# Second attention in steps of two units with query quarters in four column groups, pair sums on GpSimd, low weight halves after it, expert loops written out

## The chip, the core and the metric

The kernel runs on one core of one Trainium2 chip. A core has five engines with an instruction queue each: TensorE (PE, matrix products into PSUM; PEld are its weight loads), VectorE (DVE), ScalarE (ACT), GpSimd (POOL) and SyncE (SP, which here only starts DMAs). They wait for one another through semaphores. The metric is the time of one execution in microseconds (us); lower is better.

## What is computed

A graph attention layer, then a transformer block with a mixture of experts, over 2048 tokens of width 256. The change touches the block's attention (8 heads of width 32, no mask) and the expert stage.

```python
q = (x @ Wq + bq).reshape(b, s, H, HD)            # k and v alike; H 8, HD 32, s 2048
scores = jnp.einsum('bqhd,bkhd->bhqk', q, k) / jnp.sqrt(jnp.float32(HD))
attn = jax.nn.softmax(scores, axis=-1)
o = jnp.einsum('bhqk,bkhd->bqhd', attn, v).reshape(b, s, d) @ Wo + bo
h = _layernorm(x + o, ln1_g, ln1_b)
probs = jax.nn.softmax(t @ gate_W + gate_b, axis=-1)
idx, gw = jnp.argmax(probs, axis=-1), jnp.max(probs, axis=-1)
hid = jax.nn.gelu(jnp.einsum('nd,edf->enf', t, W1) + b1[:, None, :])
out_all = jnp.einsum('enf,efd->end', hid, W2) + b2[:, None, :]   # each token takes its expert's row, times gw
```

## The kernel before

Everything is one program for each engine, written in the order of execution; semaphores carry the waits. It has stages one after the other: norm, projections and the masked attention of the graph layer (called G), the norm, projections and unmasked attention of the block (F), its output projection with residual and second norm, the gate and the routing, a scatter of the tokens into expert order in DRAM, and the expert products.

**Attention F.** PE makes the value projections (`project_values`, line 841, two products for the two halves of the width and one of a row of ones with the bias), ACT copies each tile out of PSUM and stores it in DRAM. SP loads a head's keys, queries and values again from DRAM. The softmax is taken with the exact row maximum: for each head PE first makes all 64 score blocks of 128 queries by 512 keys (`max_block`, 863, banks 6 and 7), and DVE takes each block's maximum (`block_max`, 1253). The maxima are transposed on PE, negated on DVE and written by DMA as one more row of the query operand, so that the scores of the second product come out reduced by them. Those go in units: one key tile (128) against one half of the queries (1024), in two banks (`scores`, 932), two units in flight. ACT exponentiates a unit (746) into a ring of four buffers. `values` (956) multiplies it with the values and with ones for the denominators: four f32 products of 32 columns each, for two query quarters, in PE's four column groups of one bank. A head is 32 units: 16 key tiles of the first query half, then 16 of the second. Beside head h's units, PE makes the maximum blocks of head h + 1, at most three a unit. The f16 operands hold a high and a low part in 96 or 97 rows, and each f16 product of 128 rows is written as four products of 32 columns (`by_columns`, 856). After each half, DVE takes the reciprocal of the denominators (1331) and multiplies (1334). Head 0's 64 blocks all stand ahead of its units, mixed with the last value projections.

**Expert weights.** GpSimd loads each chunk of W1 and W2 (32 of 128 x 1024 f32) into a ring of two buffers, rounds it to f16 (623) and subtracts for the low half (625): W1 from the end of the first attention on, W2 in the first heads of F. During the rest of F it has nothing to do.

**Second norm.** For each of 16 token tiles DVE adds the residual (1401, 1405), takes statistics (1186), and in halves of eight tiles normalises in two passes (1414, 1418). PE transposes the tiles for the gate (1086) and makes the logits (1077). Then DVE routes, and GpSimd scatters the tokens (643).

**Experts.** 23 tiles of 128 tokens, in pairs. PE, ACT, DVE and SP have a loop over the pairs with a register as counter; PE and DVE load the expert numbers of four tiles into registers at each turn.

Of the kernel before, what the change touches and what calls it, by code (L numbers as in the profile page):

```python
# [64 lines left out]
KB = 1024  # L65

# [12 lines left out]
def fused_graph_ffn(nc, x, adj, gW, fW, out):  # L79
    ctx = ExitStack()  # L80
    with ctx:
# [70 lines left out]
        identt = sb("identt", [P, P], BF16)  # L152
        ones = sb("ones", [P, P], F32)
# [78 lines left out]

        F = Names()
        F.masked, F.dim, F.chunks, F.scale, F.max_rows = False, 32, 2, 32 ** -0.5, 96
        F.max_steps = [j for j in range(4, UNITS) if j not in (T + 1, T + 2, T + 3)]
        F.jobs = T * NB + 2
        for A in (G, F):

            A.store_step = 16 * 2 * (P // A.dim)
            A.turned = 2 + A.masked + sum(len(max_units(A, j)) for j in range(TURN_NEXT + 1))  # L240
        F.d, F.s = scratch("ffn", 256), attention_sems("ffn")
        F.ka = [at(124 + 8 * i, [97, N], F16) for i in range(2)]
        F.qa = [at(128 + 8 * i, [97, N], F16) for i in range(2)]
        F.v = [at(140 + 2 * i, [P, T, 32], F32) for i in range(2)]
        F.p = at(144, [P, RING, GQ], F32)
        F.r = at(160, [P, BLOCK], F32)
        F.o = at(20, [P, 2, BLOCK], F32)
        F.row = [F.qa[i][96:97, :] for i in range(2)]
        F.ones_row = [F.ka[i][96:97, :] for i in range(2)]
        F.oT = [at(kb, [P, N], F32) for kb in (124, 194)]  # L250
        F.loads, F.rests, F.early = 4, 1, 7
        F.bank, F.banks, F.extra = 4, 4, 0
# [49 lines left out]
        s_w_split = sem("expert_weights_split")  # L302
        s_hsum = sem("attention_residual")
# [54 lines left out]
        def _(sp):  # L358
# [61 lines left out]

            def load_rest(A, h, p, second=True, values=True):
# [4 lines left out]
                if values:  # L426
                    sp.dma_start(A.v[p], A.d.v[:, :, bass.ds(h * A.dim, A.dim)]).then_inc(A.s.rest[p], 16)
# [23 lines left out]
            def attention(A):  # L451
                for i in range(2):
                    sp.wait_ge(A.s.qk_stored[i], A.store_step * A.chunks)
                for h in range(2):
                    if A is G and h == 0:
# [7 lines left out]
                if A is F:  # L463
                    load_gate_vectors()
                if A is F:
                    sp.wait_ge(A.s.drained, TURN_UNIT + 1)
                    row_half(A, 0, 0)

# [25 lines left out]
                if not A.masked:  # L494
                    sp.wait_ge(s_w_split, 2 * 4 * EXPERTS)
# [5 lines left out]
                if not A.masked:  # L501
                    sp.wait_ge(A.s.pv, i * (2 * UNITS) + (RING + UNITS))
# [4 lines left out]
                for qp in range(2):  # L507
                    store_group(A, i, 1, qp, last=True)

# [8 lines left out]
            attention(F)  # L518
# [12 lines left out]
            with sp.Fori(0, TILE_PAIRS - 1) as i:  # L531
# [8 lines left out]
        def _(pool):  # L540
            pool.memset(ident[:, :], 0.0).then_inc(s_const, 1)
            pool.memset(ones[:, :], 1.0).then_inc(s_const, 1)
            for s in (G.s, F.s):

                pool.sem_inc(s.exp, SCORE_SLOTS)
                pool.sem_inc(s.pv, RING)
                pool.sem_inc(s.summed, SUMS)
                pool.sem_inc(s.tail, 1)
                pool.sem_inc(s.evac, 2)
                pool.sem_inc(s.row_in[1], 16)  # L550
                pool.sem_inc(s.o_stored[0], 32)
                pool.sem_inc(s.o_stored[1], 32)
# [55 lines left out]
            def split_weights(first, src, hi, lo, width):  # L608

                for c in range(2 * EXPERTS):  # L610
                    n = first + c
                    if n >= 2:
                        pool.wait_ge(s_w_split, 2 * (n - 1))
                    pool.dma_start(w_in[:, n % 2, :].rearrange("p (a b) -> p a b", b=width), src(c))\
                        .then_inc(s_w_in[n % 2], 16)
# [967 lines left out]
```

## Time and profile before

| | us |
|---|---|
| three timed runs | 1699.69, 1698.51, 1698.14 |
| their median | 1698.51 |
| the profiled execution | 1698.11 |
| its span, first instruction to last | 1696.4 |
| PE busy in the span | 1519.5 (90%) |
| DVE, ACT, GpSimd busy | 1074.4, 934.9, 698.9 |
| mean granted clock of PE | 0.938 of full speed |

A timeline row gives start and length of instructions that follow on one another; `[0.31 <-DVE ...]` is the engine's idle time ahead of them and what ended it. Matmuls overlap: the distance of two starts tells more than a length. "issue" is time in which the engine waited for nothing that the profile shows. An engine's share of the span is a mean over stages with different limits, so the rows below are taken by stage.

### The profile page before, as it was taken

To read this page: it belongs to the slowest core of one execution; us is meant where nothing else is said; L and a number is where in the kernel's file an instruction comes from. 1 tells how busy PE (TensorE), PEld (TensorE's weight loads), DVE (VectorE), ACT (ScalarE), POOL (GpSimd) and SP (SyncE) were. 2 spreads that over 40 slices of the span, in tenths; PEclk is the share of its full clock that TensorE was granted. 3 is DMA by queue.
4 is the path that set the end of the run, shared out by engine and by line. 5 is a ranking of instruction groups with operands and counts; after the bars stand their busy time and mean duration, and the time that the engine had idled before them with its cause. 6 is when DMAs were issued, how large, how long until landed. Compare 5 with 4: busy or idle time off the path is not lost.

```text
span 1696.4 us, 34052 instructions
## 1 busy us (share of the span) xinstructions
PE 1519.5 (90%) x13071; PEld 682.8 (40%) x13072; DVE 1074.4 (63%) x2255; ACT 934.9 (55%) x1113; POOL 698.9 (41%) x398
## 2 busy tenths in 40 slices
PE   5588799999999999999889999999999998638996
PEld 2233344443444444335432233333333333527775
DVE  4366576767767776614535788788888855624553
ACT  2244688888888888893210355555555564113232
POOL 2000388878888887894570950000000000042333
PEclk9799899999999999999875799999999999569999
DMA  9933302021120202020572330110110110031110
GB/s 215 284 106 107 80 7 57 8 57 32 38 57 7 57 7 57 1 94 7 188 236 58 115 95 5 29 33 5 30 33 5 30 45 8 0 99 44 52 40 12
DMA packets 83577, 103.55 MB, mean 61 GB/s; under 512 B 50316, under 2 KB 61518, under 8 KB 82736
## 3 DMA queue, kind: packets, MB, share of 16 engines
q1 hardware_dynamic: 66112, 60.32, 13.8%
q0 software_dynamic: 10640, 34.53, 7.2%
q10 hardware_dynamic: 6688, 6.82, 1.2%
q8 instruction: 94, 1.54, 0.4%
q14 instruction: 43, 0.35, 0.1%
HBM read 74.78 MB, written 33.86 MB: 64 GB/s over the span
## 4 chain that ended last, share of the span: by engine, by line
PE 75%; DVE 11%; POOL 5%; issue 4%; DMA 3%; ACT 1%; SPq 1%; DVEq 0%; POOLq 0%; ACTq 0%
PE ps L859 29%; PE ps L967 23%; PE ps L837 5%; DVE amax L1264 4%; POOL arena L603 4%; PE ps L847 3%; PE ps L1140 2%; PE ps L1132 2%; PE ps L1051 2%; DVE arena L1331 2%; PE ps L1134 1%; PE ps L1133 1%; PE ps L1141 1%; PE ps L1142 1%; DMA arena<-arena 1%
## 5 line engine op out<-in xcount | busy, mean ns | idle before, releaser
L859 PE MATMUL ps<-arena 128*64 128x512 f16 (+3 forms) x7168 | 693.8, 390 | 38.9 <-DVE amax L1258 14.3
L746 ACT ACTIVATE arena<-ps 128x1024 f32<-128x1024 f32 x512 | 522.5, 1022 | 298.3 <-PE ps L859 292.4
L603 POOL TENSOR_TENSOR arena<-arena 128x1024 f32<-128x1024 f32 x208 | 491.8, 2364 | 265.3 <-ACT arena L746 238.8
L967 PE MATMUL ps<-arena 128*64 128x512 f32 (+1 forms) x2048 | 531.6, 597 | 10.5 <-ACT arena L746 10.2
L859 PEld LDWEIGHTS ps<-arena 128*64 128x64 f16 (+3 forms) x7168 | 276.9, 102 | 598.8 <-issue 231.4
L1258 DVE CUSTOM_DVE_ANT_0 arena<-ps,arena 128x512 bf16<-128x512 f32 x512 | 341.1, 691 | 90.9 <-PE ps L859 89.3
L1264 DVE TENSOR_REDUCE amax<-ps 128x1 f32<-128x512 f32 x512 | 331.5, 688 | 99.3 <-PE ps L859 97.2
L724 ACT ACTIVATE ps<-arena 128x1024 f32<-128x1024 uint8 x258 | 265.1, 1028 | 10.8 <-PE ps L909 2.7
L970 PE MATMUL ps<-arena,ones 128*32 128x512 f32 x1024 | 265.9, 597 | 0.0
L643 POOL DMA_INDIRECT sorted_tokens<-arena,slot_row x16 | 15.6, 978 | 490.4 <-DVE slot_row L1481 485.8
L967 PEld LDWEIGHTS ps<-arena 128*64 128x64 f32 (+1 forms) x2048 | 125.1, 123 | 115.3 <-ACT arena L746 35.2
L801 ACT ACTIVATE arena<-ps,b_tile 128x128 f32<-128x128 f32 x184 | 50.1, 383 | 120.0 <-PE ps L1134 120.0
L837 PE MATMUL ps<-arena 128*128 128x512 f32 x192 | 91.5, 631 | 17.7 <-DVE arena L1250 16.2
L1322 DVE RECIPROCAL arena<-ps 128x512 f32<-128x512 f32 x16 | 53.7, 3358 | 63.2 <-PE ps L990 63.2
L1132 PE MATMUL ps<-arena 128*128 128x128 f16 x368 | 78.1, 228 | 4.2 <-DVE arena L1531 1.2
L1134 PE MATMUL ps<-arena 128*128 128x128 f16 x368 | 80.0, 229 | 0.0
L1133 PE MATMUL ps<-arena 128*128 128x128 f16 x368 | 77.7, 225 | 0.0
L1331 DVE RECIPROCAL arena<-ps 64x512 f32<-64x512 f32 x16 | 53.8, 3360 | 34.3 <-PE ps L970 33.9
L659 POOL DMA_INDIRECT out<-arena,slot_meta x23 | 26.1, 1136 | 112.8 <-DVE arena L1531 112.8
L625 POOL TENSOR_TENSOR arena<-arena 128x1024 f16<-128x1024 f32 x32 | 68.1, 2127 | 2.6
L847 PE MATMUL ps<-arena 128*128 128x512 f32 (+1 forms) x128 | 60.7, 591 | 5.6 <-DMA arena<-ffn_q 3.0
L707 ACT ACTIVATE arena<-ps 128x512 f16<-128x512 f32 x32 | 19.0, 597 | 83.3 <-PE ps L837 63.1
(146 smaller groups left out, 1254.7 us busy)
## 6 DMA issues: line engine op xcount, KB each, us to landing
arena<-in_L_ffn_W POOLq DMA_DIRECT2D x32, 512.0 KB, 4.4
arena<-in_adj POOLq DMA_DIRECT2D x16, 512.0 KB, 20.3
arena<-gnn_q SPq DMA_DIRECT2D x21, 256.0 KB, 5.1
gnn_q<-arena SPq DMA_DIRECT2D x16, 256.0 KB, 6.8
gnn_k<-arena SPq DMA_DIRECT2D x16, 256.0 KB, 4.4
gnn_v<-arena ACTq DMA_DIRECT2D x16, 256.0 KB, 4.6
arena<-gnn_v SPq DMA_DIRECT2D x8, 512.0 KB, 5.9
arena<-gnn_k SPq DMA_DIRECT2D x7, 512.0 KB, 4.3
```

What stands on the lines that cost most here:

```text
L603: pool.tensor_tensor(total, first, A.p[:, n % RING, :], ALU.add).then_inc(A.s.summed, 1)
L724: nc.scalar.activation(ps[:, slot:slot + 2, :], mask_cols[:, kt, qp * GQ:(qp + 1) * GQ].rearrange("p (a b) -> p a b", a=2), ACT.Copy, scal ...
L746: nc.scalar.activation(A.p[:, n % RING, :].rearrange("p (a b) -> p a b", a=2), ps[:, slot:slot + 2, :], ACT.Exp, scale=A.scale).then_inc(A ...
L837: m = pe.matmul(ps[:, A.bank + j % A.banks, :], w[:, kc, c * P:(c + 1) * P], nT[:, kc, b * BLOCK:(b + 1) * BLOCK], start=kc == 0, stop=kc ...
L847: m = pe.matmul(bank, nT[:, kc, t * P:(t + 1) * P], A.wv[:, kc, :], start=kc == 0, stop=kc == KC - 1 and A is G)
L859: m = pe.matmul(bank[c:c + A.dim, :], weights[:, c:c + A.dim], moving, start=start, stop=stop, skip_group_check=onto)
L967: m = pe.matmul(acc[A.dim * half:A.dim * (half + 1), :], A.v[p][:, kt, :], pr, start=first_kt, stop=last_kt)
L970: m = pe.matmul(acc[64 + 32 * half:96 + 32 * half, :], ones[:, 0:32], pr, start=first_kt, stop=last_kt)
L1132: pe.matmul(bank, high, sTh[:, p, k, :], start=k == 0, stop=False)
L1134: m = pe.matmul(bank, low, sTh[:, p, k, :], start=False, stop=k == KC - 1)
L1258: nc.vector.tensor_tensor_reduce(out=A.junk[:, u % 2, :], in0=bank, in1=mask_rows[:, qt, mb * BLOCK:(mb + 1) * BLOCK], scale=1.0, scalar=- ...
L1264: nc.vector.tensor_reduce(amax[:, qt, mb:mb + 1], bank, AX.X, ALU.max)\
```

## The change

**Steps.** F gets functions of its own (`second_attention` on PE, DVE and SP, `second_exps` on ACT). Both query halves run in one step, the second five key tiles behind the first (`LAG`), through all heads without a break: 128 tiles, 133 steps. In a step PE makes one unit of scores for each half and, with one set of four products, the values of both units of the step before: the four query quarters are the four column groups of bank 4. The denominators leave that set. GpSimd adds the exponentials of two neighbouring key tiles (`add_pair`), and every second step PE multiplies ones with the sums of both halves into bank 5. The exp ring has six buffers instead of four.

**Maxima.** Four blocks stand in each step, one ahead of each of scores, values, scores and the rest. Of head 0, 32 blocks stand ahead of the first step and eight in each of the first four. The transposes come a few steps after their blocks.

**Copies.** ACT copies each half's values and denominators out of PSUM (four copies a head), DVE takes the reciprocal from SBUF in four parts of 128 columns, in four steps, and the product a step later. The value bias is added by DVE as it copies the projection out of PSUM, and all 16 projections stand ahead of the first maxima. Keys have three buffers instead of two.

**Weights.** W1 as before. The high halves of W2 are loaded by casting DMAs straight into place, one each eight steps, issued by GpSimd; the first two f32 chunks are loaded ahead. The 16 subtractions for the low halves stand behind the attention in GpSimd's queue.

**Loops.** The four expert loops become Python loops, so that their bodies stand in the program ten times.

On PE, one step. In order: `arena` are buffers in SBUF, `ps` is PSUM, `ones` the matrix of ones; L859 and L1035 are score products, L967 and L1081 those with the values, L970 and L1095 those with ones; `ffn_drained` counts maxima taken, `ffn_exp` exps, `ffn_summed` pair sums. Before, a unit in the middle of a head:

```order
L967 MATMUL ps<-arena 32x512 [waits ffn_exp]
L970 MATMUL ps<-arena,ones 32x512
L967 MATMUL ps<-arena 32x512
L970 MATMUL ps<-arena,ones 32x512
L859 MATMUL ps<-arena 32x512 [waits ffn_drained]
L859 MATMUL ps<-arena 32x512 x3
L859 MATMUL ps<-arena 32x512 [waits ffn_drained,ffn_exp]
L859 MATMUL ps<-arena 32x512 x11
L859 MATMUL ps<-arena 32x512 [waits ffn_drained]
L859 MATMUL ps<-arena 32x512 x3
```

After, the second part of a step with denominators:

```order
L1081 MATMUL ps<-arena 32x512 [waits ffn_exp]
L1081 MATMUL ps<-arena 32x512 x3
L1035 MATMUL ps<-arena 32x512 [waits ffn_drained]
L1035 MATMUL ps<-arena 32x512 x3
L1035 MATMUL ps<-arena 32x512 [waits ffn_exp]
L1035 MATMUL ps<-arena 32x512 x7
L1035 MATMUL ps<-arena 32x512 [waits ffn_drained]
L1035 MATMUL ps<-arena 32x512 x3
L1095 MATMUL ps<-arena,ones 32x512 [waits ffn_summed]
L1095 MATMUL ps<-arena,ones 32x512 x3
```

The ones left the value set and stand at the step's end, one set for two steps; the four value products now serve two units.

On GpSimd, the queue ahead of the token scatter (`sorted_tokens`); `in_L_ffn_W` are the expert weights in DRAM. Before, the last chunks of W2, done early in the attention:

```order
L614 DMA arena<-in_L_ffn_W 128x4x256 [waits expert_weights_split]
L623 CAST arena<-arena 128x1024 [waits expert_weights_in0]
L625 TENSOR_TENSOR arena<-arena 128x1024 [waits expert_weights_split]
L623 CAST arena<-arena 128x1024 [waits expert_weights_in1]
L625 TENSOR_TENSOR arena<-arena 128x1024 [waits expert_weights_split]
L643 DMA sorted_tokens<-arena,slot_row 2944x258 [waits routing]
```

After, the attention's last sums and the first two of the 16 subtractions:

```order
L769 DMA arena<-in_L_ffn_W 128x4x256
L761 TENSOR_TENSOR arena<-arena 128x1024 [waits ffn_denominators_full,ffn_exp] x6
L733 TENSOR_TENSOR arena<-arena 128x1024 [waits expert_weights_in0,ffn_denominators_full,expert_weights_split,ffn_pv,second_weights_high_in]
L721 DMA arena<-in_L_ffn_W 128x4x256 [waits expert_weights_split]
L733 TENSOR_TENSOR arena<-arena 128x1024 [waits expert_weights_split,expert_weights_in1]
L721 DMA arena<-in_L_ffn_W 128x4x256 [waits expert_weights_split]
```

The pair sums came into this queue, and the subtractions moved from ahead of them to between the attention's end and the scatter.

The core of the diff:

```diff
+LAG = 5
+F_RING = 6
...
+def step_tiles(s):
+
+    return [(qp, s - LAG * qp) for qp in range(2) if 0 <= s - LAG * qp < F_TILES]
...
+def den_tiles(s):
+
+    return [(qp, g) for qp, g in ((0, s - 3), (1, s - 2 - LAG)) if s % 2 == 0 and 0 < g < F_TILES]
...
+def step_blocks(s):
+
+    first = [(0, u) for u in range(32 + 8 * s, 40 + 8 * s)] if s < 4 else []
+    h, quarter = (s - 2) // T + 1, (s - 2) % T
+    return first + ([(h, u) for u in range(4 * quarter, 4 * quarter + 4)] if s >= 2 and h < HEADS else [])
...
+RECIP_STEP, O_STEP = 9, 13
...
@@ gpsimd
+            def add_pair(qp, g):
+
+                pool.wait_ge(F.s.exp, unit_no(qp, g) + 1)
+                if g >= 5:
+                    pool.wait_ge(F.s.den, den_no(qp, g - 4) + 1)
+                tiles = [F.p[:, unit_no(qp, k) % F_RING, :] for k in (g - 1, g)]
+                pool.tensor_tensor(F.sum[:, qp, g // 2 % 2, :], tiles[0], tiles[1], ALU.add).then_inc(F.s.summed, 1)
+
+            for s in range(F_END):
+                for qp, g in step_tiles(s):
+                    if g % 2 == 1:
+                        add_pair(qp, g)
+                if s % 8 == 4 and s // 8 < W:
+                    c = s // 8
+                    pool.dma_start(chunk(w2h, c).rearrange("p (a b) -> p a b", b=D), second_weights(c)).then_inc(s_w2h, 16)
+
+            pool.wait_ge(s_w2h, 16 * W)
+            pool.wait_ge(F.s.pv, F_END)
+            pool.wait_ge(F.s.den, den_no(1, F_TILES - 1) + 1)
+            for c in range(W):
+                n = W + c
+                pool.wait_ge(s_w_in[n % 2], 16 * (n // 2 + 1))
+                low_part(n, chunk(w2h, c), chunk(w2l, c), 2 * W + c)
+                if c + 2 < W:
+                    pool.wait_ge(s_w_split, 2 * W + c + 1)
+                    load_weights(n + 2, second_weights(c + 2), D)
...
@@ tensor
+                for t in range(T):
+                    project_values(F, t)
+                for u in range(T * NB // 2):
+                    max_block(0, u)
+                turn_maxima(0, 0)
+                pe.wait_ge(F.s.v_out, T)
+                pe.wait_ge(F.s.ones_row, 3)
+                for s in range(F_END + 3):
...
+                    blocks(0)
+                    if (0, s) in tiles:
+                        scores(0, s)
+                    blocks(1)
+                    if 1 <= s <= F_END:
+                        values(s - 1)
+                    blocks(2)
+                    if (1, s - LAG) in tiles:
+                        scores(1, s - LAG)
+                    blocks(3)
+                    if den_tiles(s):
+                        denominators(den_tiles(s))
+                    for h, qp in step_turns(s):
+                        turn_maxima(h, qp)
...
-            with pe.Fori(0, TILE_PAIRS - 1) as i:
+            for i in range(TILE_PAIRS - 1):
```

## Rows read from the trace of the kernel before

**Rows 1.** Windows: us; busy us (x) of PE, PEld, DVE, ACT, POOL; clock; DMA.
```profile
875.00:944.00 69.00, 64.75 (x311) 18.71 (x313) 40.65 (x65) 4.74 (x10) 25.31 (x21) 0.50 0.30 91
...
944.00:1354.00 410.00, 390.00 (x5094) 132.16 (x5090) 329.94 (x474) 217.39 (x213) 51.83 (x39) 0.99 0.14 37
...
1354.00:1422.00 68.00, 65.75 (x815) 20.77 (x815) 27.94 (x38) 45.19 (x44) 0.00 (x0) 1.00 0.11 31
...
1426.30:1476.00 49.70, 35.68 (x143) 30.47 (x144) 37.05 (x108) 6.23 (x18) 0.00 (x0) 0.66 0.01 3
...
1511.00:1696.00 185.00, 158.08 (x1702) 129.26 (x1702) 86.43 (x183) 50.72 (x185) 55.75 (x46) 0.95 0.15 44
```

**Rows 2.** Timeline, last head: start, length, engine, line, operation; [idle before, releaser].
```profile
1403.76 0.62 PE L967 MATMUL ps<-arena 128*32 128x512 f32 x1
...
1403.97 1.02 ACT L746 ACTIVATE arena<-ps 128x1024 f32<-128x1024 f32 x1 [0.27 <-PE ps L859]
...
1404.64 0.62 PE L859 MATMUL ps<-arena 97*32 97x512 f16 x8
...
1405.08 0.59 PE L967 MATMUL ps<-arena 128*32 128x512 f32 x1
```

**Rows 3.** Timeline, a head with maxima beside it: hand-over from PE to DVE.
```profile
1108.85 1.05 PE L859 MATMUL ps<-arena 96*32 96x512 f16 x16 [0.33 <-DVE amax L1264]
...
1109.30 1.34 DVE L1264 TENSOR_REDUCE amax<-ps 128x1 f32<-128x512 f32 x2 [0.40 <-PE ps L859]
```

**Rows 4.** Chain of waits, whole span: start, length, engine, line.
```profile
1287.68 3.37 DVE arena L1331
...
1349.09 3.37 DVE arena L1331
```

**Rows 5.** Timeline, value projections and first maxima.
```profile
860.05 1.13 PE L847 MATMUL ps<-arena 128*128 128x256 f32 x4
...
864.78 0.39 ACT L714 ACTIVATE arena<-ps 128x256 f32<-128x256 f32 x1 [2.56 <-DMA ffn_v<-arena]
...
869.76 1.76 DVE L1302 MEMSET arena<- 1x2048 f16 x1 [0.37 <-issue]
...
924.57 20.52 DVE L1264 TENSOR_REDUCE amax<-ps 128x1 f32<-128x512 f32 x29
```

**Rows 6.** GpSimd: one line's durations min/median/max, and one timeline row.
```profile
L603 POOL TENSOR_TENSOR arena<-arena x208: 2343/2357/3152, 195.7 to 779.9; 128x1024 f32<-128x1024 f32 x104
...
L614 POOL DMA_DIRECT2D arena<-in_L_ffn_W x16: 756/758/782, 926.2 to 993.4; - x16
...
DMA to landing us min/median/max: 3.7/3.9/8.0
...
934.59 2.12 POOL L625 TENSOR_TENSOR arena<-arena 128x1024 f16<-128x1024 f32 x1
```

**Rows 7.** DVE and GpSimd at the same time: timeline rows, and one DVE line's durations.
```profile
743.01 5.65 POOL L603 TENSOR_TENSOR arena<-arena 128x1024 f32<-128x1024 f32 x2
...
744.14 2.31 DVE L1341 TENSOR_TENSOR arena<-arena 128x1024 f32<-128x1024 f32 x1 [22.57 <-ACT arena L746]
...
L1223 DVE TENSOR_SCALAR arena<-arena,mv,small x32: 403/409/2278, 12.5 to 822.7; 128x256 f32<-128x256 f32 x32
```

**Rows 8.** Timeline, end of the second attention.
```profile
1420.79 0.62 PE L967 MATMUL ps<-arena 128*32 128x512 f32 x1 [0.23 <-ACT arena L746]
...
1421.92 3.36 DVE L1331 RECIPROCAL arena<-ps 64x512 f32<-64x512 f32 x1 [17.00 <-PE ps L970]
...
1426.84 0.48 DVE L1405 SCALAR_TENSOR_TENSOR arena<-arena,small 128x256 f32<-128x256 f32 x1
```

**Rows 9.** Timeline, second norm and first token scatter.
```profile
1462.40 3.25 DVE L1418 SCALAR_TENSOR_TENSOR arena<-arena,small 128x256 f32<-128x256 f32 x8
...
1486.93 1.07 POOL L643 DMA_INDIRECT sorted_tokens<-arena,slot_row  x1 [485.83 <-DVE slot_row L1481]
```

**Rows 10.** Waits of PE in the expert stage: us in total, times, longest.
```profile
PE ps L1105 <- issue: 11.8, 10, 1.6
```

More of the change, by code:

```diff
@@ L542, in _ @@
             pool.memset(ones[:, :], 1.0).then_inc(s_const, 1)
[L543 to L552, printed above, removed]
+            pool.sem_inc(G.s.exp, SCORE_SLOTS)
+            pool.sem_inc(G.s.pv, RING)
+            pool.sem_inc(G.s.summed, SUMS)
+            pool.sem_inc(G.s.tail, 1)
+            pool.sem_inc(G.s.evac, 2)
+            pool.sem_inc(G.s.row_in[1], 16)
+            pool.sem_inc(G.s.o_stored[0], 32)
+            pool.sem_inc(G.s.o_stored[1], 32)
             pool.sem_inc(s_hid, 4)
@@ L607, in _ @@
             add_probabilities(G)
[L608 to L615, printed above, removed]
-                    if c:
-                        split(n - 1, hi, lo, c - 1)
-                split(first + 2 * EXPERTS - 1, hi, lo, 2 * EXPERTS - 1)
@@ L807, in _ @@
             gelus(1, 1)
-            with act.Fori(0, TILE_PAIRS - 1) as i:
+            for i in range(TILE_PAIRS - 1):
                 for p in range(2):
@@ L839, in project, with project_values @@
                 m.then_inc(s_mmD, 1)
[L841 to L843 removed]
+            def project_values(A, t):
+                if t >= 2:
                     pe.wait_ge(A.s.v_out, t - 1)
                 bank = ps[:, 4 + t % 2, 0:A.chunks * P]
[L846 to L853 removed]
+                for kc in range(KC):
+                    m = pe.matmul(bank, nT[:, kc, t * P:(t + 1) * P], A.wv[:, kc, :], start=kc == 0, stop=kc == KC - 1)
+                m.then_inc(A.s.v_full, 1)
@@ L911, in attention @@
                     for u in range(NB * (T - 1), NB * T):
-                        first_max(u)
-                else:
-                    for t in range(A.early):
-                        project_values(A, t)
-                    pe.wait_ge(A.s.loaded[0], 16 * A.loads)
-                    for u in range(T * NB):
-                        t, part = A.early + u // NB, u % NB // 2
-                        if u % 2 == 0 and t < T:
-                            project_values(A, t, part)
                         first_max(u)
@@ L1154, in _ @@
             hidden_and_out(1, 1, None, e[1])
-            with pe.Fori(0, TILE_PAIRS - 1) as i:
+            for i in range(TILE_PAIRS - 1):
                 e = experts_of(2 * i, 4)
@@ L1542, in _ @@
             dve.wait_ge(s_b2_in, 16)
-            with dve.Fori(0, TILE_PAIRS - 1) as i:
+            for i in range(TILE_PAIRS - 1):
                 e = experts_of(2 * i, 4)
```

360 lines of the change are left out of this document (287 added, 73 removed).

## The prediction

> **What bounds the kernel now.** The profiled execution took 1698.11 us around a span of 1696.4 us, so 1.7 us lie outside the span; the median of the three timed runs is 1698.51 us, 0.4 us above. I make the sum against 1698.1. I read the windows first [rows 1], cut where the work changes. From 944 to 1422 us, the second attention, PE is busy 456 of 478 us: it is the bound, DVE has 358 us, ACT 263 us, and GpSimd almost nothing after 1000 us. From 1426 to 1476 us (output projection, second norm, gate) DVE is the bound and GpSimd does nothing. From 1511 us (experts) PE again. So the change takes PE work out of the first stretch and puts GpSimd work into both.
>
> Second, the unit of PE work. In the last head no maxima stand in the way: the value set (four f32 matmuls in four column groups) starts at 1403.76 and the next at 1405.08, with the scores (two sets of four f16 matmuls) between, 0.44 us from 1404.64 to 1405.08 [rows 2]. So a unit is 1.31 us: scores 0.44, values and denominators 0.87. One f16 set is 0.22 us, and a maximum block is one such set.
>
> Third, the head. In the chain the last reciprocals of two heads stand 61.4 us apart [rows 4]. Pure PE work is 32 x 1.31 + 64 x 0.22 = 56.0 us; 5.4 us, 9%, are waits: DVE must empty the two banks of maxima in time, and each reciprocal keeps it 3.37 us.
>
> **The change, part by part. The step.** Two units now make one step: scores 2 x 0.44, four blocks 4 x 0.22, one value set for both units 0.87, and every second step one denominator set of 0.87, so 0.435. Sum 3.06 us, against 2 x 1.31 + 0.88 = 3.50 us. This rests on four different moving tiles sharing PE as two do now.
>
> Then the waits. DVE starts a maximum 0.45 us after its block starts on PE (1108.85 to 1109.30) and takes 0.69 us of its own (two make 1.34, so 0.65 behind each other) [rows 3]. With a few hundredths for the semaphore a bank is free 1.19 us after its block began. Followed through two steps of the new PE order: after the denominators the blocks are apart by 0.66, 1.09, 0.66 us and no bank is late; in the step without denominators blocks 3 and 4 begin only 0.88 us before the next blocks on their banks, 0.31 us too close, and the first of the two waits makes room for the second. Exps hide behind that: scores start to exp end is 0.66 + 1.02 us [rows 2], and the values that need the later exp come 1.85 us after its scores. So two steps take 6.13 + 0.31 = 6.44 us, 3.22 a step. Per head I add 2 us: four quarter reciprocals of 0.84 us on DVE, of which two fall where a bank is late (1.0), the product of the outputs (0.4), the transposes (0.6). Steps 4 to 113 have four blocks: 110 x 3.22 + 7 x 2 = 368.2 us. Bounds: no wait at all, 3.06 a step and nothing per head, 31.6 us less; waits twice as dear, 3.38, 17.6 us more.
>
> Steps 114 to 132 have no maxima. There values start, scores of the second half 0.87 us later, their exp ends 1.68 after that, then the next values: 0.87 + 1.68 + 0.06 = 2.61 us, longer than PE's work. 19 x 2.61 = 49.6 us.
>
> **The entry.** All 16 value projections now stand ahead of the first maxima. One takes 1.06 us at 2.4 GHz (four matmuls 1.13 us, overlapping) and waits for the store of two tiles before [rows 5]; from 875 us PE was granted 0.50, 1.2 GHz [rows 1], where it takes double. From 858 us I put tile 6 at 876 and nine more at 1.7 to 2.3 us: 896. Three memsets of 1.76 us: 901. 32 blocks at 20.52 / 29 = 0.71 us each [rows 5]: 924. Transpose, negation and the row's transfer, 4 us: 928. The other 32 blocks stand in steps 0 to 3, DVE-bound at 0.65 to 0.71: step 4 starts at 950 us. The bias product goes from PE, the addition comes to DVE, which idles there.
> Then the last exp ends at 950 + 368.2 + 49.6 = 1367.8 us; now it ends at 1420.7 [rows 8].
>
> **The tail.** Now from the last exp to the residual (0.51 us ahead of the row at 1426.84) it is 5.6 us: values, reciprocal 3.36, product 0.68 [rows 8]. After, GpSimd sums the last pair (2.36 [rows 6]), PE multiplies it 0.87, ACT copies out about 0.6, then the same: 8.4 us, and 1.2 us for a GpSimd instruction in the way of the product (below). The residual starts at 1377.4 instead of 1426.3: **48.9 us gained**.
>
> **The low halves of the second weights.** Their 16 subtractions at 2.12 us leave the attention, whose DVE reads PSUM, and run right after it, beside the residual and the norm. GpSimd's queue: subtraction 2.12, wait 0.3, DMA issue 0.76 = 3.2 us each, and the transfer's 3.9 us to landing [rows 6] just fits behind a pair. 16 x 3.2 = 51 us from 1371: done at 1422 to 1435. The token scatter behind it in the queue waits for routing, now 60 us behind the residual's start [rows 9], so at 1437 or later: hidden.
>
> But DVE is not free beside it. At 743.01 GpSimd runs two additions; DVE's addition of two SBUF tensors starts at 744.14 and takes 2.31 us: it ends 1.1 us after GpSimd's first ended at 745.4, and GpSimd's second took 3.2 instead of 2.36 [rows 6, 7]. A tensor_scalar beside the first split took 2.28 instead of 0.41 us [rows 7]. They take turns, whole instructions. In the stretch from 1426 to 1476 the second residual step (0.48 a tile) and both norm passes (3.25 per eight tiles) have two SBUF inputs [rows 8, 9]. About 14 subtractions fall there; in the norm passes each costs DVE up to 2.12 us, in the residual, where 0.9 us of PSUM and one-input work goes on, about 1.3. At 1.6 each 22 us, less 3 us that PE's transposes have spare: **19 us lost**. Bounds: 0, and 16 x 2.12 = 34 us.
> The Trainium skill says the same (SBUF — State Buffer, Who interferes with whom): a DVE instruction with two SBUF inputs and a GpSimd one that reads SBUF exclude each other for the whole instruction. By that rule alone the loss would lie between 0 and 34 us; the trace agrees.
>
> The new casting loads of the high halves (16 in the attention) cost GpSimd 0.76 us each beside additions of 2.36 in steps of 3.22: its slack of 0.86 a step holds them.
>
> **Experts.** At ten turns of the loop PE idles 11.8 us in all [rows 10]. The loads of four registers stay; branch and register arithmetic go. No row parts them: 0 to 11.8 us, I take **3 us gained**, near the low end, since PE idled 1.2 us too where the loop had ended.
>
> Sum: 1698.1 - 48.9 + 19 - 3 = 1665 us.
>
> **Rivals.** (1) *The subtractions cost DVE nothing*, since it slips in while GpSimd issues DMAs: 1645. For it: only a few collisions stand in the trace. Against: both rows where they meet. (2) *GpSimd sets the pace*: an addition held up as the longest one, 3.15, plus 0.3 [rows 6] is 3.45 a step: 1665 + 110 x 0.23 = 1690. Against: DVE's maxima read PSUM. (3) *All of the loop's idle time goes*: 1656. (4) *Slower: four different moving tiles don't share PE as two do.* Then the value set costs 1.74 and the denominators 0.87 a step: 4.37 instead of 3.22, 110 x 1.15 + 14 x 0.88 = 139 us more, 1804. It decides from a set of 1.04 us: 129 steps x 1.5 x 0.17 = 33 us, the whole gain. Against: two different halves already share it at 0.87 [rows 2].
> The Trainium skill (Runtime: NRT & Kernel Launch, Instruction fetch mechanics) says that a taken branch out of the fetched window stalls until its target is fetched. That is rival 3.
>
> **How the numbers follow.** Forecast 0.60, rival 1 0.13, rival 2 0.10, rival 3 0.07, rival 4 0.06, an unnamed slower case 0.04. The range reaches down to rival 1 with some of the step's waits gone (1638) and up to dear waits with the full loss beside the norm (1665 + 17.6 + 12 = 1695). About 0.2% (3.4 us) can be told from no change. Faster 0.87, same 0.03, slower 0.10.
>
> **What would show it.** Steps of 3.2 us while maxima run and 2.6 in the last head; step 4 near 950; last exp near 1368; two f32 sets of 0.87 us; the norm passes of eight tiles at 5 to 9 us instead of 3.25, and residual to routing 19 us longer; GpSimd's last subtraction before routing ends; turns of the expert loop shorter by 0.3 us. I am wrong if steps last over 3.4 us, if the entry is much longer than to 950, or if DVE's norm is not stretched.

## The result, and the profile after

The changed kernel took 1690.79 us (median of five runs, 1687.47 to 1692.58), the kernel before 1698.94 us beside it: ratio 0.9947, 95% interval 0.9931 to 0.9962. The forecast was 1665. It is faster, by 8 us where 33 were expected, though the time lies inside the range. The profiled execution has a span of 1689.0 us against 1696.4: 7.4 us less.

I cut both traces at the same three events: the start of the first residual, the end of the row that writes `slot_row` (the routing's row numbers), and the start of the row that writes `slot_expert` 1.0 us later.

| stretch | before, us | after, us | change | forecast |
|---|---|---|---|---|
| start to first residual | 1426.3 | 1402.5 | -23.9 | -48.9 |
| residual to `slot_row` | 60.3 | 82.65 | +22.3 | +19 |
| `slot_expert` to the end | 208.8 | 202.9 | -5.9 | -3 |

So two of three terms came within 3.3 us, and the first, the largest, gave half. The windows, cut as in [rows 1] (first four steps, steps with maxima, last head, norm, experts):

```profile
927.80:961.20 33.40, 27.65 (x207) 7.14 (x201) 25.39 (x41) 4.11 (x5) 5.39 (x3) 0.60 0.07 9
961.20:1340.00 378.80, 354.61 (x4821) 129.25 (x4817) 324.34 (x494) 237.59 (x244) 264.85 (x122) 0.99 0.16 30
1340.00:1392.00 52.00, 42.45 (x483) 13.21 (x475) 9.38 (x11) 36.45 (x39) 41.70 (x20) 1.00 0.20 47
1402.40:1450.40 48.00, 20.57 (x48) 12.77 (x48) 46.51 (x69) 0.21 (x1) 39.40 (x27) 0.61 0.58 146
1505.60:1689.00 183.40, 158.61 (x1702) 128.31 (x1702) 85.29 (x184) 51.38 (x185) 56.98 (x48) 0.96 0.17 48
```

The second row still has PE busy 355 of 379 us. The first shows what the forecast left out: PE at a granted clock of 0.60 on average. ScalarE has one exp in each of steps 0 to 4, so the timeline of ScalarE shows these steps as gaps between rows:

```profile
927.85 1.02 ACT L872 ACTIVATE arena<-ps 128x1024 f32<-128x1024 f32 x1 [31.08 <-PE ps L1035]
933.98 1.02 ACT L872 ACTIVATE arena<-ps 128x1024 f32<-128x1024 f32 x1 [5.10 <-PE ps L1035]
941.19 1.02 ACT L872 ACTIVATE arena<-ps 128x1024 f32<-128x1024 f32 x1 [6.19 <-PE ps L1035]
951.77 1.02 ACT L872 ACTIVATE arena<-ps 128x1024 f32<-128x1024 f32 x1 [9.55 <-PE ps L1035]
961.19 1.02 ACT L872 ACTIVATE arena<-ps 128x1024 f32<-128x1024 f32 x1 [8.40 <-PE ps L1035]
```

Steps 0 to 3 take 6.1, 7.2, 10.6 and 9.4 us, 33.3 in all. The forecast had 22.

The last head answers to [rows 2]. Scores start 0.44 us ahead of values, two value sets 2.62 us apart:

```profile
1375.74 0.61 PE L1035 MATMUL ps<-arena 97*32 97x512 f16 x8
1376.18 1.06 PE L1081 MATMUL ps<-arena 128*32 128x512 f32 x8
1377.07 0.62 PE L1035 MATMUL ps<-arena 97*32 97x512 f16 x8
1378.80 1.07 PE L1081 MATMUL ps<-arena 128*32 128x512 f32 x8 [1.12 <-ACT arena L872]
```

From 1376.18 to the scores at 1377.07 is 0.89 us: a value set, whose four matmuls (two records each) have four different moving tiles, takes what it took with two: 0.88 by the starts in [rows 2], which the prediction read as 0.87. Four moving tiles share PE.

In most places with maxima a step with denominators takes 3.46 us and one without 2.93, by the starts of the exps: 3.195 on average. The prediction's own working gives 3.50 and 2.94 for the two, the latter with its wait of 0.31 us. But once in each of heads 0 to 5 there is a hole. Timelines of VectorE, GpSimd and ScalarE around step 14 of one head:

```profile
1046.57 2.87 DVE L1663 TENSOR_TENSOR arena<-arena 128x512 f32<-128x512 f32 x1
```
```profile
1045.71 0.77 POOL L769 DMA_DIRECT2D arena<-in_L_ffn_W  x1
1046.50 2.38 POOL L761 TENSOR_TENSOR arena<-arena 128x1024 f32<-128x1024 f32 x1
```
```profile
1045.75 1.02 ACT L872 ACTIVATE arena<-ps 128x1024 f32<-128x1024 f32 x1 [0.70 <-PE ps L1035]
1046.94 1.03 ACT L872 ACTIVATE arena<-ps 128x1024 f32<-128x1024 f32 x1 [0.17 <-PE ps L1035]
1050.98 1.02 ACT L872 ACTIVATE arena<-ps 128x1024 f32<-128x1024 f32 x1 [3.01 <-PE ps L1035]
```

VectorE's output product (L1663) lies over GpSimd's pair addition (L761) and ends 0.56 us behind it; the exp behind comes 4.04 us after the last one instead of 1.73. Six products of 128x512 take 2.87 us and have such a hole behind them. The seventh, of head 6, falls in the last head, where no maxima stand; it starts at 1360.21, ahead of the next addition at 1360.50, takes 0.69 us, and no hole follows. Over all heads (durations of the line in ns, min, median, max):

```profile
L1663 DVE TENSOR_TENSOR arena<-arena x9: 682/2865/2873, 1046.6 to 1399.4; 128x512 f32<-128x512 f32 x7, 64x512 f32<-64x512 f32 x2
```

In the norm, the groups of VectorE from 1400 to 1486 us (line, busy us, mean ns) answer to [rows 8, 9], where the residual's second operation took 0.48 us and eight of a norm pass 3.25 together:

```profile
L1732 DVE SCALAR_TENSOR_TENSOR arena<-arena,small 128x256 f32<-128x256 f32 x16 | 21.3, 1330 | 0.6
L1745 DVE SCALAR_TENSOR_TENSOR arena<-arena,small 128x256 f32<-128x256 f32 x16 | 10.4, 717 | 0.0
L1741 DVE SCALAR_TENSOR_TENSOR arena<-arena,mv 128x256 f32<-128x256 f32 x16 | 8.8, 620 | 0.1
L1728 DVE SCALAR_TENSOR_TENSOR arena<-arena,small,ps 128x256 f32<-128x256 f32 x16 | 7.5, 466 | 0.0
L1452 DVE BATCH_NORM_STATS2 stats<-arena 128x6 f32<-128x256 f32 x16 | 6.8, 427 | 0.6
```

The three lines with two SBUF inputs are stretched. L1728, one input of which is PSUM, and L1452, with one input, are not. GpSimd's subtractions run from 1395.6 to 1450.5 us beside them, as forecast.

### The profile page after: what moved, and what is told of

It reads as the page before. It is cut to its first block and busy times, and to the rows that moved or that the text cites. A ratio compares the mean times of both kernels' runs of the same rounds, so it can differ in the third digit from the quotient of the medians.

```text
span 1689.0 us, 32783 instructions
## 1 busy us (share of the span) xinstructions
PE 1459.6 (86%) x12526; PEld 673.7 (40%) x12527; DVE 1089.6 (65%) x2278; ACT 947.0 (56%) x1130; POOL 997.8 (59%) x526
## 5 line engine op out<-in xcount | busy, mean ns | idle before, releaser
L714 POOL TENSOR_TENSOR arena<-arena 128x1024 f32<-128x1024 f32 x208 | 492.0, 2365 | 264.6 <-ACT arena L924 238.0
L761 POOL TENSOR_TENSOR arena<-arena 128x1024 f32<-128x1024 f32 x128 | 302.8, 2381 | 184.7 <-ACT arena L872 171.5
L1133 PE MATMUL ps<-arena 128*64 128x512 f16 (+1 forms) x3072 | 387.9, 383 | 19.8 <-DVE amax L1524 14.3
L1035 PE MATMUL ps<-arena 96*32 96x512 f16 (+1 forms) x4096 | 302.8, 399 | 41.7 <-DVE amax L1638 33.6
L1133 PEld LDWEIGHTS ps<-arena 128*64 128x64 f16 (+1 forms) x3072 | 171.7, 109 | 315.9 <-issue 134.9
L1232 PE MATMUL ps<-arena 128*64 128x512 f32 x1024 | 265.3, 597 | 4.4 <-ACT arena L924 4.1
L1035 PEld LDWEIGHTS ps<-arena 96*32 96x32 f16 (+1 forms) x4096 | 105.8, 97 | 286.7 <-DVE amax L1638 173.8
L1081 PE MATMUL ps<-arena 128*32 128x512 f32 x1024 | 143.0, 604 | 9.6 <-ACT arena L872 9.6
L1232 PEld LDWEIGHTS ps<-arena 128*64 128x64 f32 x1024 | 69.0, 137 | 57.1 <-ACT arena L924 17.3
L1316 PE MATMUL ps<-arena 128*128 128x256 f32 x192 | 53.0, 437 | 28.8 <-DVE arena L1728 28.7
```

The source lines that it names most:

```text
L714: pool.tensor_tensor(total, first, A.p[:, n % RING, :], ALU.add).then_inc(A.s.summed, 1)
L761: pool.tensor_tensor(F.sum[:, qp, g // 2 % 2, :], tiles[0], tiles[1], ALU.add).then_inc(F.s.summed, 1)
L1035: m = pe.matmul(bank[c:c + F.dim, :], weights[:, c:c + F.dim], moving, start=True, stop=True)
L1081: m = pe.matmul(ps[32 * quarter:32 * quarter + 32, 4, :], F.v[h % 2][:, kt, :], F.p[:, unit_no(qp, g) % F_RING, half * BLOCK:(half + 1) * ...
L1133: m = pe.matmul(bank[c:c + A.dim, :], weights[:, c:c + A.dim], moving, start=start, stop=stop, skip_group_check=onto)
L1232: m = pe.matmul(acc[A.dim * half:A.dim * (half + 1), :], A.v[p][:, kt, :], pr, start=first_kt, stop=last_kt)
```

## Experiments

All are the kernel after with the edit shown. In e1, e2 and e7 the experts' matmuls read the high half of the second weights where the low half belongs, so the result lacks the low part. Medians stand beside the 1690.8 us of the kernel after.

**e1: no subtractions in the norm.**

```diff
-                low_part(n, chunk(w2h, c), chunk(w2l, c), 2 * W + c)
-                if c + 2 < W:
-                    load_weights(n + 2, second_weights(c + 2), D)
...
-                    w2 = [w[:, bass.ds(expert * (FC * D), FC * D)] for w in (w2h, w2l)]
+                    w2 = [w[:, bass.ds(expert * (FC * D), FC * D)] for w in (w2h, w2h)]
```

> The kernel after without GpSimd's 16 subtractions for the low halves of the second weights and without the 16 loads that feed them; the matmuls of the experts read the high half in place of the low one, so the same matmuls run on other data and the result differs. In the kernel after, the first residual starts at 1402.5 and the last routing row is done at 1485.1: 82.6 us, against 60.3 before. Theory T1 (the lock: a subtraction of GpSimd on two SBUF inputs and a VectorE instruction on SBUF inputs exclude one another): the stretch falls to about 60 us, the median by some 22 us, to about 1669. Rival R1 (the norm is longer for another reason, such as the order of the instructions or the tile at which PE starts): the stretch stays at 80 or more and the median stays within 3 us of 1690.

**e2: the loads alone.** As e1, but with `load_weights` kept.

> As e1, but the 16 loads of the second weights in 32 bits stay, at the same places in GpSimd's queue; only the subtractions are left out (the matmuls again read the high half in place of the low one). T1 (the lock between GpSimd and VectorE): first residual to last routing row about 60 us, as in e1. Rival R2 (the transfers slow the norm, not the subtractions): the stretch stays near 80 us here, and is short in e1 alone.

Measured: residual to `slot_row` 60.4 us in both (82.65 in the kernel after, 60.3 before). The same groups in e2:

```profile
L1730 DVE SCALAR_TENSOR_TENSOR arena<-arena,small 128x256 f32<-128x256 f32 x16 | 7.8, 485 | 0.6
L1743 DVE SCALAR_TENSOR_TENSOR arena<-arena,small 128x256 f32<-128x256 f32 x16 | 6.5, 483 | 0.0
L1739 DVE SCALAR_TENSOR_TENSOR arena<-arena,mv 128x256 f32<-128x256 f32 x16 | 6.5, 481 | 0.1
```

Against the kernel after the three groups lose 13.5, 3.9 and 2.3 us, 19.7 of the 22.3. So the subtractions cost the whole 22.3 us and the transfers nothing: T1 holds, R1 and R2 fall. The Trainium skill (SBUF — State Buffer, Who interferes with whom) says that only the port pair which VectorE and GpSimd share causes contention, and that a DMA never contends with a compute engine. The first agrees with the 22.3 us that go with the subtractions, the second with the 60.4 us with and without the loads.

But the times are 1643.3 us (e1, median) and 1645.8 (e2, one run): 47.5 and 45.0 us less, not 22. The part from `slot_expert` to the end fell too, from 202.9 to 180.7 and 182.1 us. Neither theory had this. It is taken up in e7.

**e3: the output product on GpSimd.**

```diff
             for s in range(F_END):
...
                         add_pair(qp, g)
+                h, t = s // T - 1, s % T
+                if 0 <= h < HEADS - 1 and t == O_STEP:
...
+                    pool.tensor_tensor(F.o[:, :], F.acc[:, :], F.r[:, :], ALU.mult).then_inc(F.s.evac, 1)
...
-                        if t == O_STEP:
-                            head_out(h, every, NB * (h + 1), 2 * h + 2, F.s.o_stored)
```

> The kernel after with one move: the output product of heads 0 to 6 (128x512, both inputs in SBUF) goes from VectorE to GpSimd, behind GpSimd's pair additions of the same step. Theory T2 (VectorE's product collides with a pair addition of GpSimd, and the row maxima behind it come late): the long step of each of these heads, 5.8 us and in two heads 6.7 to 6.9, falls to 3.2 to 3.5, so 2.5 to 3.5 us a head, 17 to 24 us in all, median about 1670. Rival R3 (the step is long for the maxima's transposes or the reciprocals, or GpSimd has no room for the product and its additions come late in its place): the long step stays or moves a step on, and the median stays within 4 us.

Measured: 1672.2 us, ratio to before 0.9849 (0.9833 to 0.9865), below the kernel after by 18.6 us by the medians and by 16.7 by the two ratios to before (0.9947 - 0.9849, times 1699). The hole is gone; GpSimd does the product in 1.29 us between two additions, and the exps go on at 1.7 us:

```profile
1045.12 2.40 POOL L761 TENSOR_TENSOR arena<-arena 128x1024 f32<-128x1024 f32 x1
1047.47 1.29 POOL L773 TENSOR_TENSOR arena<-arena 128x512 f32<-128x512 f32 x1
1048.71 2.36 POOL L761 TENSOR_TENSOR arena<-arena 128x1024 f32<-128x1024 f32 x1
```
```profile
1047.31 1.02 ACT L879 ACTIVATE arena<-ps 128x1024 f32<-128x1024 f32 x1 [0.70 <-PE ps L1042]
1049.04 1.02 ACT L879 ACTIVATE arena<-ps 128x1024 f32<-128x1024 f32 x1 [0.71 <-PE ps L1042]
```

From step 4's exp to the last exp's end it is 413.7 us instead of 430.65: 16.9 us, 2.4 a head. T2 holds, R3 falls. The expectation speaks of seven heads, but only six have the hole: four lose about 2.3 us each, and two of them, with two more late exps behind it, about 4. The seventh product costs nothing. So an operation of 0.7 us had cost 16.9 us in six places: the maxima behind it came late, and PE waits for their banks. Why two of the six lose more was not looked into.

**e4: PE kept busy at the start.**

```diff
                 for t in range(T):
                     project_values(F, t)
+                    if t >= 2:
+                        beside_values(2)
                 for u in range(T * NB // 2):
                     max_block(0, u)
+                    if u == 1:
+                        beside_values(12)
+                    beside_maximum(0, u)
```

`beside_values(n)` is n matmuls of 128x512 in f32 whose result nobody reads, `beside_maximum` one more maximum block of four; the latter also stands behind head 0's blocks in steps 0 to 3.

> The kernel after with matmuls that nobody reads, so that PE stays busy from the value projections to step 3: two of 128x512 behind each value projection from the third on, twelve behind the second block of maxima, and one more block of four behind each block of head 0. In the kernel after, the granted clock is 0.50 from 900 to 935 and mostly 0.50 to 960, and steps 0 to 3 take 33.3 us. Theory T3 (half of the loss at the start is PE at 1.2 GHz: VectorE waits for it 8 us in steps 0 to 3): the clock reads near 1.00 from 900 on, steps 0 to 3 take 26 to 28 us and the median falls by 4 to 8 us. Rival R4 (VectorE's 40 maxima bound these steps, whatever the clock): the clock rises, but steps 0 to 3 stay at 31 us or more and the median within 2 us. If the clock stays at 0.50 the extra blocks take PE's time, and the median rises by up to 20 us.

**e9: fewer of them.**

```diff
-                    if t >= 2:
-                        beside_values(2)
+                    if t >= 3:
+                        beside_values(1)
...
-                        beside_values(12)
+                        beside_values(7)
```

> As e4 on the kernel after, with fewer of the unread matmuls where they cost time: one instead of two behind each value projection (from the fourth on) and seven instead of twelve behind the second block of maxima; the blocks beside head 0's maxima stay. In e4 the clock read 1.00 and steps 0 to 3 took 28.3 us instead of 33.3, but the first exp came at 935.5 instead of 927.9, since two of these matmuls took 1.8 us between projections and twelve took 10.6 us. T3 (the clock, once its price is small): clock near 1.00 from 900 on, first exp at 924 to 928, steps 0 to 3 at 28 to 29 us, median 4 to 9 us below 1690.8. Rival R4 (the load that keeps the clock up costs as much as it gives): the first exp is at 932 or later, or the clock falls to 0.50 again, and the median stays within 2 us of the kernel after.

Windows of the kernel after, of e4 and of e9, each from about 900 us to the first exp, and for e4 and e9 then steps 0 to 3:

```profile
900.00:927.80 27.80, 20.68 (x141) 4.09 (x145) 23.71 (x37) 0.00 (x0) 0.00 (x0) 0.50 0.12 20
```
```profile
900.00:935.40 35.40, 32.52 (x313) 9.49 (x315) 26.61 (x40) 1.49 (x2) 0.00 (x0) 1.00 0.11 20
935.40:963.70 28.30, 25.24 (x328) 8.66 (x319) 24.93 (x41) 4.09 (x4) 5.41 (x3) 0.93 0.09 10
```
```profile
900.00:924.00 24.00, 21.77 (x278) 5.00 (x280) 22.19 (x37) 0.00 (x0) 0.00 (x0) 1.00 0.15 23
924.00:953.90 29.90, 26.90 (x328) 8.62 (x319) 24.65 (x41) 4.09 (x4) 5.40 (x3) 0.89 0.08 10
```

e4: the clock reads 1.00, steps 0 to 3 take 28.3 us, 5.1 less, but the first exp comes 7.6 us later: 1692.6 us, ratio 0.9958 (0.9941 to 0.9976), not to be told from the kernel after. That is neither theory's outcome: T3's mechanism was there, and its price ate it. e9 pays less: first exp at 924.06, steps 0 to 3 in 29.9 us (the clock was down to 0.54 once more from 944 to 949 us), 1681.9 us, ratio 0.9901 (0.988 to 0.9921). T3 holds: 8.9 us by the medians, 7.8 by the ratios, though steps 0 to 3 stayed above its 28 to 29. Every matmul added is work more, so the gain can only come of what they do to the clock or to the order in time. In the profile the last exp ends 10.2 us earlier: 3.8 by the first exp, 3.5 in steps 0 to 3, and 2.9 behind them, for which no cause was tested.

**e11: head 1's maxima begun at step 4.**

```diff
     h, quarter = (s - 2) // T + 1, (s - 2) % T
+    if s < 2 + T:
+        one = range(5 * (s - 4), 5 * (s - 3)) if s < 12 else range(4 * s - 8, 4 * s - 4)
+        return first + [(1, u) for u in one if u >= 0]
```

> The kernel after with head 1's maxima begun at step 4 instead of step 2: 8 blocks in each of steps 0 to 3, five in each of steps 4 to 11, four from step 12 on. In the kernel after, steps 2 and 3 hold 12 blocks each and take 10.6 and 9.4 us; the forecast had counted 8, and 22 us for steps 0 to 3. Theory T6 (the extra four blocks are what makes them long, at 0.7 us each and a little more): steps 2 and 3 take 6 to 7.5 us each, steps 0 to 3 together 26 to 28; steps 4 to 11 are then bound by VectorE's five maxima at 3.3 to 3.6 us instead of 3.2, which gives 1 to 3 us back; median 3 to 6 us below 1690.8. Rival R9 (steps 2 and 3 are long for the turn, the row's landing or the clock): they stay at 9 us or more, and the median does not fall.

Measured: 1686.0 us (0.9926, 0.9909 to 0.9942), 4.8 below the kernel after by the medians, 3.6 by the ratios. Steps 2 and 3 are now like the two ahead of them:

```profile
939.81 1.02 ACT L875 ACTIVATE arena<-ps 128x1024 f32<-128x1024 f32 x1 [5.39 <-PE ps L1038]
946.36 1.02 ACT L875 ACTIVATE arena<-ps 128x1024 f32<-128x1024 f32 x1 [5.53 <-PE ps L1038]
953.35 1.02 ACT L875 ACTIVATE arena<-ps 128x1024 f32<-128x1024 f32 x1 [5.97 <-PE ps L1038]
```

Steps 0 to 3 take 26.1 us, 7.2 less; from step 4's exp to the last exp's end it is 433.1 us, 2.4 more, so much is given back. T6 holds, R9 falls.

**e6: the subtractions in the attention.** This has e3's edit as well.

```diff
+                if s % 8 == 6 and s // 8 < W:
...
+                    low_part(n, chunk(w2h, c), low_out, 2 * W + c)
...
+                    sp.wait_ge(s_w_split, 2 * 2 * EXPERTS + c + 1)
+                    sp.dma_start(w2l_d[c], low_out).then_inc(s_low_stored, 16)
...
+                for e in range(EXPERTS):
+                    sp.dma_start(w2l[:, e * 2048:(e + 1) * 2048].rearrange("p (a b) -> p a b", a=2),
+                                 w2l_d[2 * e:2 * e + 2].rearrange("a p b -> p a b")).then_inc(s_w2l, 16)
```

> e3 (the output product on GpSimd) with the 16 subtractions of the second weights' low halves moved back into the attention: GpSimd makes one every eight steps, behind its pair addition of step 8c+6, SyncE stores each to DRAM, and after the attention eight loads of 512 KB bring them to their place. An addition takes 2.12 us of a step of 3.2, so one more operation of 2.12 us every eight steps leaves GpSimd 1.05 us behind for one step and no more. Theory T1 with room on GpSimd: first residual to last routing row falls from 82.6 to about 61 us while the steps stay at 3.2, the part behind it stays at 203: median 1651 or so. Rival R6 (GpSimd paces once it has the subtractions too): the attention takes 1 to 2 us more for each of the 16, and 16 to 30 us of it come back: median 1667 or more.

Measured: 1651.04 us, ratio 0.9714 (0.9701 to 0.9727). Residual to `slot_row` is 60.4 us, the part from `slot_expert` 202.8. From step 4's exp to the last exp's end it is 416.9 us, 3.2 more than in e3: 0.2 for each of the 16. Where these fall in the steps was not traced, and runs with the same steps differ by 1.8 us in this stretch (429.1 us in e7, 430.95 in e5). From the last exp to the residual it is 8.7 us instead of 10.6. T1 holds, R6 falls.

**e7: one address.** The last two lines of e1's diff, nothing else.

> The kernel after with one edit: the third matmul of each pair of down products reads the high half of the second weights where it should read the low half, so the result differs; subtractions, loads and waits all stay. In e1 and e2 the part from the last routing row to the end took 180.7 and 182.1 us instead of 202.9, though it held the same matmuls; what differs is that both operands then start at one address, so that PE computes 184 run-time addresses fewer of 1104. Theory T5 (in the experts' part PE's own queue paces, at about 0.12 us for each address computed at run time): 181 to 182 us here too, with the norm unchanged at 82.6, median 1668 to 1670. Rival R7 (the shorter part in e1 came of GpSimd's missing work or of earlier loads): 202 to 203 us here.

**e8: high and low half by one matmul.** On e6.

```diff
-                        pe.matmul(bank, hid_h[:, p, c, :], high, start=c == 0, stop=False)
-                        pe.matmul(bank, hid_l[:, p, c, :], high, start=False, stop=False)
-                        m = pe.matmul(bank, hid_h[:, p, c, :], low, start=False, stop=c == FC - 1)
+                        pe.matmul(bank, hid_h[:, p, c, :], both, start=c == 0, stop=False)
+                        m = pe.matmul(bank[:, 0, :], hid_l[:, p, c, :], high, start=False, stop=c == FC - 1)
```

> e6 with the down products' high and low halves of the weights read by one matmul of 2x256 columns into two halves of a bank, which VectorE adds up with one more operation per tile (some 0.42 us, 23 tiles); for this the low halves, the token rows and some buffers of the experts change places. PE then computes 920 run-time addresses instead of 1104 and issues 184 matmuls fewer, on the right data. T5: the part from the last routing row to the end is 178 to 182 us, the median 22 to 25 below e6's. Rival R8 (columns or VectorE pace instead: two halves of 256 columns cost the same, VectorE gets 10 us more work): the part stays at 195 or more.

Measured, `slot_expert` to the end: 181.4 us in e7 (one timed run, 1668.2 us; the norm unchanged at 82.4) and 180.95 in e8 (median 1629.9, ratio 0.9583, 0.957 to 0.9596). PE in a window of 80 us inside this part, kernel after, then e7 (busy, matmuls, clock, DMA):

```profile
1530.00:1610.00 80.00, 76.02 (x824) 1.00 0.17 53
```
```profile
1530.00:1610.00 80.00, 76.21 (x955) 1.00 0.21 61
```

PE reads "busy" alike in both, at full clock, and does 824 matmuls in one and 955 in the other. Per tile of tokens and chunk of 128 hidden units (23 x 8 = 184 in all) the program of the kernel after asks for six operand addresses at run time, four for the first weights and two for the second; e7, e1 and e8 ask for five. (202.9 - 181.4) / 184 = 0.117 us for the sixth. One chunk in PE's timeline, kernel after, then e7 (L1405 is the first matmul with the second weights):

```profile
1560.97 0.28 PE L1405 MATMUL ps<-arena 128*128 x1
...
1561.59 0.23 PE L1399 MATMUL ps<-arena 128*128 128x128 f16 x1
1561.74 0.28 PE L1405 MATMUL ps<-arena 128*128 x1
```
```profile
1539.99 0.27 PE L1405 MATMUL ps<-arena 128*128 x1
...
1540.60 0.22 PE L1399 MATMUL ps<-arena 128*128 128x128 f16 x1
1540.65 0.27 PE L1405 MATMUL ps<-arena 128*128 x1
```

A chunk takes 0.77 us in the first, with a gap of 0.15 between the last two starts where e7 has 0.05, and 0.66 in the second. There the starts are 0.055 us apart behind a matmul of 128 columns and 0.11 behind one of 256, which makes 6 x 0.055 + 3 x 0.11 = 0.66: nothing but the matmuls is left. The median of the chunks inside a tile is 0.78 us in the kernel after, 0.67 in e7 and 0.66 in e8. So in the kernel after the addresses set the pace, and in most chunks of e7 the matmuls do. e8 has 184 matmuls fewer than e7, but its joined one has 512 columns and keeps the next one waiting 0.21 us, as two of 256 do, so that it is only 0.4 us shorter. No view shows the computing of an address itself. That it is the cause rests on two runs: e7 has the same matmuls but does not read the low half, e8 reads it from another place with one matmul fewer, and both lose the same time. e8's median is 21.1 us below e6's, where 22 to 25 were expected. T5 holds; R7 falls, and so does R8's price (195 or more), though columns do set the pace once the sixth address is gone.

**e5: the experts' loops as loops.** Four times:

```diff
-            for i in range(TILE_PAIRS - 1):
+            with pe.Fori(0, TILE_PAIRS - 1) as i:
```

> The kernel after with its four expert loops (PE, VectorE, ScalarE, SyncE) as loops again, as they were before; the attention part is untouched. In the kernel after, the part from the last routing row to the end takes 202.9 us. Theory T4 (writing the loops out saved what the experts' part gained): the part grows by 4 to 8 us, median by as much, to 1694 to 1699. Rival R5 (the gain has another source, such as the experts' start): the part stays within 2 us.

Measured: 1695.3 us (0.9976, 0.9967 to 0.9985), 4.5 above the kernel after (4.9 by the ratios), and 209.2 us from `slot_expert` to the end, as before (208.8). PE's waits in that part, e5 and then the kernel after (us, times, longest):

```profile
PE ps L1370 <- issue: 12.1, 10, 1.6
```
```profile
PE ps L1370 <- issue: 6.7, 10, 1.0
```

T4 holds: writing the loops out is worth 5.9 to 6.4 us. 5.4 us of it stand in these ten waits; the turn still has 0.67 us of idle time. Whether the branch, the fetching behind it or the register arithmetic took the 5.4 us stays open.

**e10 and e12: together.** e10 is e8 with e9's edit, e12 is e10 with e11's.

> e8 with the unread matmuls of e9. If the three parts of the time are apart from one another (product and subtractions, experts, start), the median is e8's 1629.9 less what e9 gains over the kernel after: 1621 to 1626. If e9 gains nothing, 1629 to 1632.

> e10 with head 1's maxima begun at step 4, as in e11. With the clock at 2.4 GHz, steps 2 and 3 of e9 take about 8 us each; T6: about 6 us each, 4 us gained there and 1 to 3 us given back in steps 4 to 11: median 1619 to 1622. Rival: no room beside steps 4 to 11, median within 1 us of e10's 1622.3.

Measured: e10 1622.31 us, ratio to before 0.955 (0.9529 to 0.9572); e12 1621.72, 0.9549 (0.9533 to 0.9565). e10 is below e8 by 7.6 us by the medians and 5.6 by the ratios, where e9 gained 8.9 and 7.8: most of it adds. In e12 steps 0 to 3 take 22.1 us instead of 28.4, and the last exp's end comes 4.3 us earlier in the profile, but the medians can't be told apart; whether e11's edit is worth anything on top of e10 stays open. Both do the whole computation and beat both kernels, by 4.5% and 4.1%.

## Why the prediction was wrong, step by step

- **PE's step** (3.06 us and waits, 3.22): 3.195 without disturbance. Right, and with it the wait of 0.31 us in steps without denominators and that four moving tiles share PE, on which the slow rival hung. Rival 2, GpSimd as pace at 3.45 a step, has nothing for it.
- **Per head 2 us** (reciprocals 1.0, product 0.4, transposes 0.6): this step failed in its size. From step 4's exp to the last exp's end the forecast had 368.2 + 49.6 = 417.8 us and 430.65 were measured, 12.9 more. e3 shows that the product alone took 16.9 us: 2.4 a head instead of 0.4 on average over the seven, in fact 2.3 to 4 in six of them and nothing in the last. Without it 413.7 us remain, 4 below the forecast. I had applied the exclusion of VectorE and GpSimd to the norm and to the tail, from [rows 7], but not to the one operation inside the attention that has two SBUF inputs, though the change puts 128 additions of 2.36 us beside it. By the rule of the Trainium skill named ahead (SBUF — State Buffer, Who interferes with whom) the product waits for a whole addition; the trace agrees: 2.87 us behind the start of an addition of 2.38, and 0.69 where the product starts first.
- **The entry** up to the first exp: forecast 928, measured 927.85. The steps on the way fit too (maxima from 901.33), but so close a fit is partly luck: in the other runs with the same entry the first exp came at 925.5 to 932.3. **Steps 0 to 3** failed: step 4 at 950 forecast, 961.19 measured. Two things were missed. The order of work puts 40 blocks there, not 32 (12 in each of steps 2 and 3), which e11 prices at 7.2 us. And PE is at 1.2 GHz for much of them, so VectorE waits for PE between blocks: the same 8 blocks a step take 26.1 us in e11, at a mean clock of 0.69, and 22.1 in e12 at 1.00, the forecast's number. "VectorE-bound at 0.65 to 0.71" holds only there. Of the three signs of being wrong that the prediction names this one came: an entry longer than to 950.
- **The tail** 9.6 us: 10.6, of which the product behind a subtraction 2.31. Near. Together with the heads and steps 0 to 3, 12.9 + 11.2 + 1.0 = 25 us are missing from the 48.9.
- **Low halves hidden from the scatter**: done at 1450.5, routing at 1485. Right, later than the 1435 forecast.
- **The lock in the norm**, 19 of bounds 0 to 34: 22.3, and e2 shows that it is all of the stretch. 14 subtractions fell there at 1.6 us each, as forecast; the 3 us that PE's transposes were to have spare did not show. Rival 1 falls.
- **Expert loops**, 3 of bounds 0 to 11.8: 5.9 in the profile, 6.4 in e5. The mechanism was right, the size low; rival 3 (all idle time gone) is wrong too, 6.7 us remain.

-23.9 + 22.3 - 5.9 = -7.5 us, which up to rounding is the 7.4 us that the span lost.

## What to carry to other kernels

When work moves to GpSimd, list every VectorE instruction with two SBUF inputs that can fall beside it, in each stretch, and price it at a whole GpSimd instruction plus what queues behind it: products of 0.7 us cost 16.9 us in six places. Then put the operation on GpSimd itself (e3), or the GpSimd work beside a stretch whose VectorE reads PSUM (e6): 40 us together. Count the blocks of a schedule from its order, not from its rule, above all in the first steps, and read at which clock PE runs there.

## What the runs showed of the hardware that was not expected

- In the experts' part the sixth run-time operand address of a chunk costs PE 0.117 us (e7, e8), while PE reads busy and its clock is 1.00. 920 addresses are left in e8, but in most chunks there the matmuls set the pace, so that a further one would be worth less.
- With PE kept busy from the value projections on, VectorE's first 32 maxima together took 19.47 us instead of 22.53 (kernel after and e9). A single one took 0.687 us before and 0.683 then; what went is time between them, as the blocks that they wait for came at clock 1.00 instead of 0.50.

```profile
901.33 22.53 DVE L1638 TENSOR_REDUCE amax<-ps 128x1 f32<-128x512 f32 x32
```
```profile
901.12 19.47 DVE L1652 TENSOR_REDUCE amax<-ps 128x1 f32<-128x512 f32 x32
```

- Even a tiny operation with two SBUF inputs waits for a whole GpSimd instruction. Two rows of the kernel after, VectorE in the norm; the second began beside the subtraction in the third and ended with it:

```profile
1423.40 0.17 DVE L1465 TENSOR_TENSOR small<-small 128x8 f32<-128x8 f32 x1
...
1423.80 2.03 DVE L1467 TENSOR_TENSOR small<-small 128x8 f32<-128x8 f32 x1
```
```profile
1423.68 2.12 POOL L733 TENSOR_TENSOR arena<-arena 128x1024 f16<-128x1024 f32 x1
```
